# Expert choice in a fused two-block kernel: maxima located per block, tokens normalised in pairs, subtractions moved

### What does this kernel compute?

```python
x = x + L0_conv(ln_c(x), ...)                 # wavelet mixer
t = to_tokens(x)
# L0_ffn(ln_t(t)):
logits = einsum('bsd,ed->bse', x, gate_w) + gate_b
probs = softmax(logits, axis=1)               # over the tokens
vals, idx = top_k(probs.transpose(0, 2, 1), 8)
gathered = take_along_axis(x, flat_idx[:, :, None], axis=1)
pooled = einsum('bked,bke->bed', gathered, topv)
h = gelu([pooled, 1] @ weight1)               # per expert, HID = 256
out = [h, 1] @ weight2
outputs.at[idx].add(out * topv)
t = t + outputs
x = from_tokens(t)
x = x + L1_conv(ln_c(x), ...)                 # four line scans with a 9-tap conv
x = from_tokens(to_tokens(x) + L1_ffn(ln_t(to_tokens(x))))   # top-2 mixture
```

### What was edited?

In the wavelet stage each block's maxima are followed, at the end of the same step, by a search for their places in that block. In the choice stage the 8 best are searched in the 128 candidates only, and each one's place is taken from the block's list by a selection with a sum. The gathered tokens are normalised and pooled in two halves, each as soon as its eight gathers have landed. The sums of the exponentials travel by a matmul of their own. Each half's subtraction is done whole within the choice stage, one on VectorE and one on GpSimd, and the apply stage has none. Three narrow operations of VectorE change their form (`tensor_scalar` to `scalar_tensor_tensor`), and a memset goes to GpSimd.

```diff
+                for k in range(NG):
+                    dve.memset(g.block_at[:, k * K0:k * K0 + K0], float(k * N))
+                link(dve.memset(g.iota[:, 0:1], 0.0))
+                n = 1
+                while n < NG * K0:
+                    link(dve.tensor_scalar(g.iota[:, n:2 * n], g.iota[:, 0:n], float(n), None, ALU.add))
+                    n *= 2
...
-                    dve.max(out=g.cand[:, p, k * K0:k * K0 + K0], in_=g.E[:, at:at + N])
+                    dve.max(out=g.cand[:, p, k * K0:k * K0 + K0], in_=g.E[:, at:at + N]).then_inc(topped, 1)
+                def block_places(pair):
+                    k, p = divmod(pair, B // 2)
+                    at = p * (TOK + PAD) + k * N
+                    dve.wait_ge(topped, pair + 1)
+                    dve.max_index(out=g.found[:, p, k * K0:k * K0 + K0], in_max=g.cand[:, p, k * K0:k * K0 + K0],
+                                  in_values=g.E[:, at:at + N])
...
+                    if c >= 8 and c % 2 == 0:
+                        block_places((c - 8) // 2)
...
+                for p in range(2):
+                    dve.max_index(out=idx[:, p], in_max=mx[:, p], in_values=g.cand[:, p])
+                link(dve.tensor_copy(place, g.found[:]))
+                link(dve.tensor_tensor(place, place, bcast(g.block_at, 1, 2), ALU.add))
...
+                dve.tensor_copy(posf, idx[:]).then_inc(indexed, 1)
...
+                dve.wait_ge(indexed, 1)
+                scrap = xcg.rearrange("p a k c -> p (a k c)").rearrange("p (i j) -> p i j", i=K0)
                 for p in range(2):
-                    dve.max_index(out=idx[:, p], in_max=mx[:, p], in_values=pair_of[p]).then_inc(indexed, 1)
-                    dve.wait_ge(indexed, p + 1)
-                    dve.tensor_single_scalar(jdx[:, p], idx[:, p], 7, ALU.logical_shift_right)
-                    link(dve.tensor_copy(own[:, p, K0:2 * K0], idx[:, p]))
+                    for i in range(K0):
+                        last = dve.scalar_tensor_tensor(scrap[:, i], g.iota, posf[:, p, i:i + 1], place[:, p],
+                                                        ALU.is_equal, ALU.mult,
+                                                        accum_out=own[:, p, K0 + i:K0 + i + 1])
+                    link(last)
                     dve.tensor_scalar(rows[:, p], own[:, p, K0:2 * K0], 2.0, base[:, p:p + 1],
                                       ALU.mult, ALU.add).then_inc(rows_ready, 1)
...
+                link(dve.tensor_copy(jdx[:], own[:, :, K0:2 * K0]))
+                link(dve.tensor_single_scalar(jdx[:], jdx[:], 7, ALU.logical_shift_right))
                 link(dve.tensor_copy(jf, jdx[:]))
                 link(dve.scalar_tensor_tensor(jf, jf, float(P), own[:, :, K0:2 * K0], ALU.mult, ALU.add))
-                dve.wait_ge(exped, 4)
+                dve.wait_ge(rows_ready, 2)
...
                 dve.wait_ge(padded_r, 3)
+                dve.wait_ge(exped, 3)
                 dve.match_replace(out=rest_of[0], in_to_replace=lst2[:, 0], in_values=padded[0], imm_value=0.0
                                   ).then_inc(removed, 1)
-                dve.wait_ge(gathered, 16 * 2 * K0)
-                link(dve.tensor_reduce(mean, gath, AXX, ALU.add))
-                link(dve.tensor_scalar(mean, mean, 1.0 / C, None, ALU.mult))
-                link(dve.tensor_tensor(xcg, gath, bcast(mean, 3, C), ALU.subtract))
-                link(dve.tensor_tensor(sqg, xcg, xcg, ALU.mult))
-                link(dve.tensor_reduce(var, sqg, AXX, ALU.add))
-                dve.tensor_scalar(var, var, 1.0 / C, None, ALU.mult).then_inc(vln, 1)
-                dve.wait_ge(vexp, 2)
-                link(dve.tensor_tensor(wgt, wgt, var, ALU.mult))
-                link(dve.tensor_tensor(xcg, xcg, bcast(wgt, 3, C), ALU.mult))
-                dve.tensor_reduce(pooled, xcg.rearrange("p a k c -> p a c k"), AXX, ALU.add
-                                  ).then_inc(pooled_r, 1)
+                for p in range(2):
+                    dve.wait_ge(gathered[p], 16 * K0)
+                    link(dve.tensor_reduce(mean[:, p], gath[:, p], AXX, ALU.add))
+                    link(dve.scalar_tensor_tensor(xcg[:, p], bcast(mean[:, p], 2, C), 1.0 / C, gath[:, p],
+                                                  ALU.mult, ALU.subtract))
+                    link(dve.tensor_tensor(sqg[:, p], xcg[:, p], xcg[:, p], ALU.mult))
+                    dve.tensor_reduce(var[:, p], sqg[:, p], AXX, ALU.add).then_inc(vln, 1)
+                    if p == 0:
+                        dve.wait_ge(swapped2, 2)
+                        link(dve.tensor_tensor(zt, pst[:, 0:2], zs, ALU.add))
+                        link(dve.reciprocal(rz, zt))
+                        link(dve.tensor_tensor(wgt, lst, bcast(rz, 2, K0), ALU.mult))
+                    else:
+                        link(dve.scalar_tensor_tensor(rzm[:, 1], rz, 1.0 / P, hpc.to_broadcast([P, 2]),
+                                                      ALU.mult, ALU.mult))
+                        dve.tensor_tensor(rzm[:, 0], rz, rzm[:, 1], ALU.subtract).then_inc(scales_r, 1)
+                    dve.wait_ge(vexp, 2 * p + 2)
+                    link(dve.scalar_tensor_tensor(wgt[:, p], wgt[:, p], -1.0, var[:, p], ALU.mult, ALU.mult))
+                    link(dve.tensor_tensor(xcg[:, p], xcg[:, p], bcast(wgt[:, p], 2, C), ALU.mult))
+                    dve.tensor_reduce(pooled[:, p], xcg[:, p].rearrange("p k c -> p c k"), AXX, ALU.add
+                                      ).then_inc(pooled_r, 1)
                 dve.wait_ge(removed, 1)
+                dve.wait_ge(exped, 4)
                 dve.match_replace(out=rest_of[1], in_to_replace=lst2[:, 1], in_values=padded[1], imm_value=0.0
                                   ).then_inc(removed, 1)
-                link(dve.tensor_scalar(rzm[:, 1], rz, hpc, 1.0 / P, ALU.mult, ALU.mult))
-                dve.tensor_tensor(rzm[:, 0], rz, rzm[:, 1], ALU.subtract).then_inc(scales_r, 1)
                 dve.wait_ge(removed, 2)
-                for p in range(2):
-                    dve.tensor_tensor(pair_of[p][:, 0:N], data_of[p][:, 0:N], pair_of[p][:, 0:N],
-                                      ALU.subtract).then_inc(done, 1)
-                dve.tensor_tensor(pair_of[1][:, REST], data_of[1][:, REST], pair_of[1][:, REST],
-                                  ALU.subtract).then_inc(done, 1)
-                dve.wait_ge(done, 3)
+                dve.tensor_tensor(pair_of[1], data_of[1], pair_of[1], ALU.subtract).then_inc(done, 1)
+                dve.wait_ge(done, 1)
...
-                                   accum_out=own[:, p, 16:17]).then_inc(exped, 1)
+                                   accum_out=zs[:, p:p + 1]).then_inc(exped, 1)
...
                 pool.memset(pT[0:C], 0.0).then_inc(padded_r, 1)
+                pool.wait_ge(padded_r, 2)
+                pool.memset(pT[C:C + 1], 1.0).then_inc(padded_r, 1)
+                pool.wait_ge(padded_r, 3)
...
-                pool.wait_ge(gathered, 16 * 2 * K0)
-                pool.wait_ge(pooled_r, 1)
                 pool.wait_ge(g.taps_hi, 4)
                 for (hi, src), (lo, _) in zip(tap_pieces(g.Thi[:], wf), tap_pieces(g.Tlo[:], wf)):
                     pool.tensor_tensor(lo, src, hi.bitcast(F32), ALU.subtract).then_inc(taps_lo, 1)
                 pool.wait_ge(taps_lo, 4)
                 pool.wait_ge(removed, 1)
-                pool.tensor_tensor(pair_of[0][:, REST], data_of[0][:, REST], pair_of[0][:, REST],
-                                   ALU.subtract).then_inc(shared, 1)
+                pool.tensor_tensor(pair_of[0], data_of[0], pair_of[0], ALU.subtract).then_inc(shared, 1)
                 pool.wait_ge(shared, 1)
...
                 pe.wait_ge(packed, 1)
-                pe.matmul(psw[:, 64:98], swapm, own.rearrange("p a b -> p (a b)"), start=True, stop=True
+                pe.wait_ge(exped, 2)
+                pe.matmul(psw[:, 64:96], swapm, own.rearrange("p a b -> p (a b)"), start=True, stop=True
                           ).then_inc(swapped2, 1)
-                pe.wait_ge(removed, 1)
+                pe.wait_ge(exped, 4)
+                pe.matmul(pst[:, 0:2], swapm, zs, start=True, stop=True).then_inc(swapped2, 1)
+                pe.wait_ge(vln, 1)
                 for i in range(4):
                     pe.matmul(pso[:], g.ident, data_of[0][:, 0:N], start=True, stop=True)
-                pe.wait_ge(vln, 1)
+                pe.wait_ge(vln, 2)
                 for i in range(3):
                     pe.matmul(pso[:], g.ident, data_of[0][:, 0:N], start=True, stop=True)
-                pe.wait_ge(pooled_r, 1)
                 for p in range(2):
+                    pe.wait_ge(pooled_r, p + 1)
                     last = pe.matmul(psp[0:C, p * 2 * E0:(p + 1) * 2 * E0], pooled[:, p], sel64,
                                      start=True, stop=True)
                 last.then_inc(poolT, 1)
...
-                    if 1 <= k < LAZY:
```

(42 more changed lines are left out.)

### What does the profiler show before the change?

How to read it: one execution, slowest core, us unless ns; L and a number is a source line. 1 busy time by engine, 2 the same in 40 slices (tenths; PEclk the granted TensorE clock), 3 DMA queues, 4 the chain that set the end, 5 groups by cost and what they waited for, 6 DMA issues and landing times. The chain is left out here.

```text
span 2092.7 us, 41958 instructions
## 1 busy us (share of the span) xinstructions
PE 1986.4 (95%) x14876; PEld 1531.1 (73%) x14876; DVE 1201.1 (57%) x2546; ACT 1036.6 (50%) x2879; POOL 610.1 (29%) x697
## 2 busy tenths in 40 slices
PE   6999993699999989999999999999999799999998
PEld 3555551377777779999999999999999544444443
DVE  5888879566666643222222222232222399999998
ACT  4888874344444413333344444444444555555552
POOL 5888864433222200000000000000000455555551
PEclk9999996799999999999999999999999899999999
DMA  4955540323232200000000000000000366666664
GB/s 113 259 178 176 177 151 16 96 81 101 82 101 91 93 22 1 0 0 0 0 4 0 0 0 0 21 0 0 0 0 0 84 159 159 160 160 158 158 149 89
DMA packets 192871, 159.16 MB, mean 76 GB/s; under 512 B 26040, under 2 KB 159192, under 8 KB 192728
## 3 DMA queue, kind: packets, MB, share of 16 engines
q1 hardware_dynamic: 191032, 156.92, 27.3%
q0 software_dynamic: 512, 0.53, 0.1%
q10 hardware_dynamic: 1184, 0.00, 0.0%
HBM read 56.73 MB, written 67.11 MB: 59 GB/s over the span
## 5 line engine op out<-in xcount | busy, mean ns | idle before, releaser
L1246 PE MATMUL s_ps<-g_ring,g_T 128*128 128x128 f32 x7620 | 857.0, 275 | 7.1 <-DVE g_ring L1293 7.1
L1246 PEld LDWEIGHTS s_ps<-g_ring,g_T 128*128 128x128 f32 x7620 | 855.9, 192 | 7.8 <-DVE g_ring L1293 7.6
L1282 DVE SCALAR_TENSOR_TENSOR g_ring<-s_ps,s_xs 128x128 f32<-128x128 f32 x508 | 148.2, 292 | 421.2 <-PE s_ps L1246 419.9
L1345 ACT ACTIVATE g_X<-g_ring 128x256 f32<-128x256 f32 x254 | 172.2, 678 | 296.5 <-DVE g_ring L1282 296.5
L1735 DVE TENSOR_TENSOR tm_Z<-tm_pg,tm_nd 128x1024 f32<-128x1024 f32 x256 | 301.2, 1208 | 3.5 <-PE tm_pg L1575 3.0
L1590 PE MATMUL tm_po<-tm_Z,g_wexp 128*64 128x512 f32 x1024 | 247.7, 605 | 0.0
L1329 ACT ACTIVATE g_X<-g_ring 64x256 f32 x256 | 106.8, 417 | 205.0 <-DVE g_ring L1282 202.8
L1282 DVE SCALAR_TENSOR_TENSOR g_ring<-s_ps,g_X 128x128 f32<-128x128 f32 x254 | 74.2, 292 | 210.8 <-PE s_ps L1246 210.8
L1672 POOL TENSOR_TENSOR g_X<-g_x,g_X 128x512 f32<-128x512 f32 x64 | 83.0, 1299 | 359.2 <-POOLq L1222 286.0
L1369 POOL MEMSET g_zero<- 128x1 f32 x1 | 0.1, 99 | 578.8 <-POOLq L1222 578.8
L1340 ACT ACTIVATE s_xs<-g_X 128x256 f32<-128x256 f32 x254 | 161.2, 636 | 0.6 <-PEq L1222 0.6
(11 more groups left out here) (283 smaller groups left out, 3001.5 us busy)
## 6 DMA issues: line engine op xcount, KB each, us to landing
tm_nd<-g_X SPq DMA_DIRECT2D x256, 128.0 KB, 2.4
g_X<-in_x SPq DMA_DIRECT2D x128, 128.0 KB, 2.9
x1s<-g_X SPq DMA_DIRECT2D x64, 256.0 KB, 2.1
x1tok<-g_X SPq DMA_DIRECT2D x64, 256.0 KB, 2.4
g_x<-x2s SPq DMA_DIRECT2D x64, 256.0 KB, 2.9
y<-tm_yo SPq DMA_DIRECT2D x128, 128.0 KB, 2.5
g_X<-x1s SPq DMA_DIRECT2D x32, 256.0 KB, 2.7
x2s<-g_X SPq DMA_DIRECT2D x32, 256.0 KB, 2.0
```

Of the source, the lines that this page charges most:

```text
L1246: last = pe.matmul(out, g.T[i][:, d * P:d * P + P], g.ring[(u - 1) % RING][:, images(c), d:d + 64], start=(d == 0), stop=(d == ND - 1))
L1282: dve.scalar_tensor_tensor(g.ring[n % RING][:, images(c), inner], conv, 0.0, x[:, images(c)], ALU.max, ALU.add).then_inc(y_ready[c], 1)
L1345: act.activation(line(*place(n)), g.ring[n % RING][:, :, inner], ACT.Copy).then_inc(stored, 1)
```

### What were the times without the change?

| | before |
|---|---|
| median time | 2090.25 us |
| the profiled execution | 2094.5 us, span 2092.7 us |
| TensorE busy | 1986.4 us (95%) |
| VectorE busy | 1201.1 us (57%) |
| ScalarE busy | 1036.6 us (50%) |
| GpSimd busy | 610.1 us (29%) |
| wavelet stage (to 316 us) | VectorE 229.5 of the 276 us from 40 to 316 |
| choice stage (316 to 382 us) | VectorE 61.0, ScalarE 27.5, GpSimd 31.8, TensorE 23.7 us; granted clock 0.63 |

### Did it help?

New time over old: 1.0031, so close to no change.

The changed kernel took 2098.88 us (median; 2096.49 to 2101.32) against 2091.6 us for the kernel before: a ratio of 1.0031, 95% interval 1.0021 to 1.0042, so it is slower by 4.4 to 8.8 us. The forecast was 2077.5 us, faster.

A forecast was written before the change was run, and what follows sets the result against it. The prediction followed VectorE through the choice stage, busy 61 of 66 us, as the bound. Its sum was 2090.3 - 11 (choice) - 3.2 (scan's first steps) + 1.7 (wavelet searches), about 2077.5 us, range 2071 to 2085.

The forecast's parts named there:

- a gain of 11 us in the stage: Choice stage: first replacement about 11.5 us earlier, tail from its end to the last subtraction unchanged; about 11 us saved.
- the overlap in the tail: Choice stage's end: VectorE's token work, second replacement and 8192-column subtraction take 29.5 us (29.1 before) while GpSimd subtracts its half.
- should end just before: Choice stage's end: GpSimd's own half, 8192 columns in about 18 us, finishes just before VectorE's last subtraction.
- a scaling of two columns: Choice stage, VectorE: took 4.95 us, ending only when GpSimd's subtraction did; forecast to go.
- a split of lines: Scan's first steps: 1.21 us against neighbours' 0.43, ending with GpSimd's subtraction; its removal saves 3.2 us over nine steps.
- The first replacement: Choice stage: starts about 11.5 us earlier, as about 6 us of short work replaces two 8192-column searches totalling 17.4 us.
- the sixteen selections: Choice stage, VectorE: one-column selections over 128 columns, estimated at 0.25 to 0.4 us each.
- The gathers were in time: Choice stage: GpSimd's gathers start about 6 us earlier and are in time for the split token arithmetic.
- The apply stage gained 3.2 us: Scan's first steps: without GpSimd's block subtractions, steps fall from 11.78 to 11.42 us, 3.2 us over nine.
- The named danger: Wavelet stage: search delays each pair's restore round the loop, 0.6 us in 32 pairs costing 19 us; slower, chance 0.05.
- 1.7 later was forecast: Wavelet stage: 512-column searches cost 1 us for all pairs, plus 0.7 for the last search behind the stage's end.

### Why was the prediction wrong?

The prediction added up VectorE's operations in the choice stage, with GpSimd subtracting one half of the data meanwhile, and made that a gain of 11 us in the stage; the stage became 7.9 us longer (64.7 to 72.6 us).

**The main cause.** The change takes away GpSimd's wait for the pooled tokens and makes its subtraction 8192 columns long instead of 4608. It now starts before VectorE has weighed the second half of the tokens. GpSimd's subtraction ran from 348.00 to 365.43 us; VectorE's weight product, eight columns that took 0.17 us for the first half, was issued at 348.06 and ended at 365.47, 17.41 us. Everything up to the experts' matmuls hangs on it. With GpSimd's subtraction held back until the tokens were pooled, and nothing else altered, the product took 0.16 us, the stage 61.9 us, and the kernel 2089.12 us (0.9981 of the kernel before, 2093.18 us beside it; the change as it stands, 1.0031). With the subtraction cut into sixteen pieces the product took 1.24 us and the kernel 2090.18. With only GpSimd's wait for the pooled tokens removed from the kernel before, that kernel took 2099.74 us, 1.0026 of it unedited. The Trainium skill (SBUF — State Buffer, "SBUF: two separate sides") names the rule: a port pair of SBUF that VectorE's two-input operations share with GpSimd's operations that read SBUF, held for a whole instruction. The traces agree in each of these numbers.

**The step that failed** is the overlap in the tail, the stretch from the end of the first replacement of chosen values to the end of the stage's last subtraction. The prediction put it at 29.5 us, "no gain" on the 29.1 before, and said that GpSimd's half "should end just before". It added up VectorE's operations at the durations that they have alone and let GpSimd's 18 us run beside them at no cost. VectorE took 46.8 us for the tail. The stall is 17.2 of that, and the 29.6 that are left fit the sum, so the durations were right and the overlap was not. Behind the stall TensorE, after 16.9 us without work, ran the experts' matmuls at a granted clock of 0.51, in 10.7 us instead of 5.6, and their path ended 3.0 us after VectorE's. From the first replacement to the next stage it took 50.2 us, against 29.6 before.

**The step fails even without the stall.** With GpSimd held back, VectorE's final subtraction of 8192 columns was booked with 17.65 us instead of 8.69, since it had to wait for GpSimd's. The two halves take turns; they do not run side by side. So even in that order the choice stage gave less than 3 us of the 11 (61.9 against 64.7). The profile of the kernel before had shown two signs: a scaling of two columns that took 4.95 us and ended 0.03 us after GpSimd's subtraction, and a split of lines of 1.21 us, against a median of 0.43, that ended 0.28 us after another. (The prediction has the split ending with it.) The prediction read each as a cost that would go, and not as a rule that would act on the new order.

**What held.** The first replacement started 12.7 us earlier within its stage (11.5 forecast; the sixteen selections ran at 0.27 us each, near the low end of the estimate). The gathers were in time but for 0.6 us. The apply stage gained 3.2 us, as forecast, and 2.3 and 2.7 in the two edited runs of the changed kernel: nine splits of 1.21 us fell to between 0.43 and 0.54. The named danger, that the wavelet stage's searches would go round its loop, did not come: 0.68 us of search took the place of 0.64 us of waiting, and the stage ended between 1.0 us earlier and 0.8 later in the three profiles that have the searches, where 1.7 later was forecast. That the time named for this danger, about 2095 us, lies near the measured one is chance. The terms of the forecast add up to 2077.8 us, not quite the 2077.5 that it states.

### What carries over to other kernels?

Before moving work to GpSimd or letting it start earlier, list what VectorE does meanwhile: in these runs its operations with two SBUF inputs waited for GpSimd's running instruction to end, however short they were, and so did some with one (below). The cost is what is left of GpSimd's instruction and not the length of the work in front. Put GpSimd's long instruction behind the last two-input operation of the critical chain, or beside replacements and reductions, or cut it into pieces; and do not halve a two-input job between the two engines and count the longer half. In a profile, look for one operation whose longest duration is many times its median: a held instruction is booked as busy, not as idle.

### What did the runs show of the hardware?

- Replacements and reductions of VectorE, which have one input, kept their time beside GpSimd's two-input subtraction: a replacement of 8200 columns took 8.69 us, and a reduction among the pieces took 1.03 us.
- One input does not make every operation safe. The scaling of two columns (`tensor_scalar`, one tensor input) took 4.95 us in the kernel before, beside GpSimd's subtraction, and 0.22 us where that was over. A `tensor_scalar` on 16 columns with constants only took 0.67 us beside GpSimd's operations on the taps, and 0.17 without them.
- The hold also delays GpSimd: of its sixteen pieces one was booked with 9.71 us, against a median of 1.27, with VectorE's subtraction of 8192 columns among them.
- GpSimd's whole subtraction took 17.43 us for 8192 columns, against VectorE's 8.69 us for as many.
- With the pieces, TensorE waited 1.8 us ahead of the last pooling matmul and then ran the experts' first matmuls in 6.30 us, at a granted clock of 0.54. Where that wait was absent they took 3.66 us, at 1.00. Whether the wait caused this was not tried.
